# Complex-state attention of an audio tower: two-frame blocks summed in 64-row quadrants, half of the drive tables on exchanged lanes, values in fp32

## The chip, the cores and the metric

The kernel runs on all 8 NeuronCores of one Trainium2 chip, one batch element on each core, with no traffic between cores. The metric is the device time of the slowest core. A NeuronCore has five engines with in-order instruction queues of their own, which are tied together by semaphores: PE (TensorE, matmul), DVE (VectorE), ACT (ScalarE), POOL (GpSimd) and SP (SyncE, which here only issues DMAs). PE writes only to PSUM, which has 8 banks of 512 fp32 columns on 128 partitions; POOL works on SBUF.

## The reference

The network has nine layers over 367 frames of 128 channels. Only the second, the attention with a complex state, is touched:

```python
q = (x @ wq_w.T + wq_b).reshape(batch, length, H, DQKV)     # H = 8 heads, DQKV = 32
k, v = ...                                                  # likewise
kv = jnp.einsum('blhi,blhj->blhij', k, v)
ph = phazor / mag * jnp.exp(-mag)                           # mag = |phazor|, (H, 32, 32), complex
prog = ph[None] ** t                                        # t = 0 .. length-1
filt = prog * phazor_init[None]
conv = ifft(fft(filt) * fft(kv))[:length]                   # causal convolution over time
conv_with_past = conv + last_conv_init * prog * ph
out_h = jnp.einsum('blhi,blhij->blhj', q, conv_with_past.real)
out = out_h.reshape(batch, length, 256) @ wout_w.T + wout_b
```

So each of the 8 x 32 x 32 pairs (i, j) of a head has a complex state that is multiplied by ph at each frame, to which k_i v_j (times a complex constant) is added, and whose real part is weighted with q_i and summed over i.

## The kernel before

**Layout.** A lane is one pair (i, j) of one head. 128 lanes (the 32 i of 4 j) fill the partitions of a tile; a head has TILES = 8 tiles, all heads LANE_TILES = 64. Time is cut into SPANS = 8 spans of SPAN = 46 frames. A step n is one span c of one head h (n = 8h + c); there are 64 steps. Two heads are a pair, whose tables are built together.

**One step.** The rotation of the state is taken out with tables, so that a real recurrence is left: POOL multiplies u = k v with the drive table (L704, 2 parts x 8 tiles x 46 frames = 736 elements on each partition). DVE runs one tensor_tensor_scan for each part, real and imaginary (L807, 8 x 48 = 384 elements with two start terms for each tile), from SBUF state and PSUM decays into PSUM. DVE turns the result back with the turn table (`turn`, L778), makes the start terms of the next span (carry, L813), makes one tile of u for a later head (`make_u`, L771, 12 tiles ahead) and multiplies the sum of the step before with q (`with_q`, L787). PE adds the two parts with an identity (`add_parts`, L520) and, twice in a head, sums z over i (`sum_rows`, L535, four tiles to four 32-column groups of the array).

**Values.** v has to be repeated 32 times onto lanes. PE makes the rows of v (L494, L501), ACT cuts them into three bf16 parts (L608), and a bf16 matmul spreads them (`fill_v`, L511).

**Tables.** For the pair after next or the next one POOL and ACT build the turn table by doubling: POOL the four small levels (L107 to L124), ACT the products of the levels 16 and 32 (L130) and of the drive table (L145, with phz_init), POOL the sums of each (L123, L124, L151) and the carries (L156 to L159). The first pair is built on POOL (tiles 0 to 7, during the layer before) and on DVE (tiles 8 to 15).

**What sets the order.** All queues are written out by hand. POOL's drive writes into `state`, two heads deep with 8 spans each: it may be up to 16 steps ahead of PE (`wait_from(pool, z_ready, n - 2 * SPANS + 1)`). On ACT the products of a table stand in the same queue as the copies of k and q that PE waits for, and PE's `fill_q(h + 1)` at span 2 waits until ACT has read k of head h + 2:

```python
def fill_q(h):
    pe.wait_ge(k_read, min(h + 2, HEADS))
```

Each layer is a block with a barrier of all engines at its end; weights come by DMA from SP, one layer early.

## Time and profile before

| | us |
|---|---|
| median of 2 runs | 702.94 (700.08 and 705.80) |
| profiled execution | 702.37 |
| its span, slowest core (core 4) | 700.6 |
| spans of the cores | 695.6 to 700.6 |
| PE busy | 519.3 (74%) |
| DVE busy | 530.2 (76%) |
| ACT busy | 307.0 (44%) |
| POOL busy | 238.6 (34%) |

The attention layer lies between 26 and 283 us of the span; the rest of the span is not touched by the change. A view of the profile gives the start and the duration of instructions; the duration of a row with xN is that from the first start to the last end. A matmul in fp32 leaves two records, one for each of its passes, so that x4 is two matmuls.

### The profile page before, as it was taken

Reading aid. Unit: us, or ns where it says so; the run is one execution under the profiler, and the core shown is the slowest. Engines: PE = TensorE matmul, PEld = TensorE weight load, DVE = VectorE, ACT = ScalarE, POOL = GpSimd, SP = SyncE. Lnnn points to the kernel's source line nnn. Section 1 sums busy time; section 2 is a strip of 40 time slices with the busy share of each in tenths; the row PEclk is TensorE's granted clock in tenths of the full one; section 3 lists DMA queues with packets and bytes.
Section 4 is the critical chain, followed back from the end, with each engine's and each line's share of the span. In section 5 each row is a group of like instructions: output and inputs, shape, how many; then the busy total and the mean of one; then the engine's idle time right before and its main releaser. Section 6 shows DMA issues by size and latency. Waiting matters only on the chain. (4 is left out here: it accounts for less than half of the span.)

```text
span 700.6 us, 7479 instructions; the slowest of 8 cores (695.6 to 700.6 us)
## 1 busy us (share of the span) xinstructions
PE 519.3 (74%) x2298; PEld 286.1 (41%) x2298; DVE 530.2 (76%) x977; ACT 307.0 (44%) x678; POOL 238.6 (34%) x261
## 2 busy tenths in 40 slices
PE   6767667675666767897277678997998366667997
PEld 3423323232222332554043335776744211126776
DVE  6679999999999998464999995588252899933311
ACT  4354554533540000425455561532113598864441
POOL 5796693694745420200456660221200000000000
PEclk9877999999997769998589999999669755559999
DMA  5300000000000000570000000000420000000000
GB/s 124 117 7 0 0 1 0 0 1 1 0 1 0 0 0 1 164 221 0 0 2 0 1 0 1 2 0 1 152 91 1 0 1 0 1 0 1 1 1 11
DMA packets 8122, 15.90 MB, mean 23 GB/s; under 512 B 3889, under 2 KB 6674, under 8 KB 7314
## 3 DMA queue, kind: packets, MB, share of 16 engines
q1 hardware_dynamic: 8082, 15.42, 7.6%
q8 instruction: 18, 0.29, 0.2%
q14 instruction: 22, 0.18, 0.1%
HBM read 15.23 MB, written 0.19 MB: 22 GB/s over the span
## 5 line engine op out<-in xcount | busy, mean ns | idle before, releaser
L520 PE MATMUL ps<-phz_state,ident 128*128 128x368 f32 x256 | 110.8, 561 | 21.5 <-DVE phz_z L787 20.5
L704 POOL TENSOR_TENSOR phz_state<-phz_u,phz_drive 128x736 f32<-128x736 f32 x64 | 101.4, 1614 | 44.8 <-DVE phz_u L771 41.7
L807 DVE TENSOR_TENSOR_SCAN ps<-ps,phz_state 128x384 f32<-128x384 f32 x128 | 115.4, 948 | 0.1
L520 PEld LDWEIGHTS ps<-phz_state,ident 128*128 128x128 f32 x256 | 49.8, 215 | 60.7 <-issue 31.1
L1795 PE MATMUL ps<-wave_wav,wave_pick 128*32 128x367 f32 x256 | 42.8, 819 | 33.9 <-ACT wave_wav L1818 33.9
L1144 POOL TENSOR_TENSOR ssm_h<-ssm_u,ssm_b_lane 128x734 f32<-128x734 f32 x32 | 51.6, 1616 | 32.0 <-DVE ssm_hc L1210 17.9
L511 PE MATMUL ps<-phz_v_parts,phz_to_lanes 96*128 96x367 bf16 x64 | 21.9, 356 | 54.1 <-DVE phz_u L771 54.1
L778 DVE TENSOR_TENSOR phz_state<-ps,phz_turn 128x736 f32<-128x736 f32 x64 | 59.2, 925 | 2.2
L1218 DVE TENSOR_TENSOR_SCAN ssm_h<-ps,ssm_h 128x734 f32<-128x734 f32 x32 | 53.7, 1680 | 1.9 <-POOL ssm_h L1144 1.5
L1077 PE MATMUL ps<-ssm_hc,ident 128*128 128x367 f32 x128 | 47.2, 493 | 0.0
L1304 PEld LDWEIGHTS ps<-moe_w,moe_hid 128*128 128x128 f32 x384 | 45.2, 192 | 3.8 <-issue 0.5
L1304 PE MATMUL ps<-moe_w,moe_hid 128*128 128x128 f32 x384 | 45.4, 275 | 0.3 <-DVE moe_acc L1456 0.3
L1907 POOL MEMSET win_mask<- 128x256 f32 x1 | 0.3, 313 | 126.8 <-issue 126.8
L1294 PE MATMUL ps<-normed,moe_w 128*128 128x367 f32 x128 | 42.6, 476 | 0.5 <-DVE normed L402 0.5
L130 ACT ACTIVATE phz_prod<-phz_turn 128x32 f32<-128x32 f32 (+1 forms) x192 | 41.5, 307 | 1.2 <-POOL phz_turn L124 1.1
L1347 ACT ACTIVATE moe_hid<-ps,moe_b 128x367 f32<-128x367 f32 x64 | 33.6, 564 | 19.2 <-PE ps L1294 18.2
L511 PEld LDWEIGHTS ps<-phz_v_parts,phz_to_lanes 96*128 96x128 bf16 x64 | 6.1, 99 | 85.6 <-DVE phz_u L771 74.1
L771 DVE SCALAR_TENSOR_TENSOR phz_u<-ps,phz_vb,phz_k_rep 128x367 f32<-128x367 f32 x64 | 37.3, 592 | 4.3 <-PE ps L511 4.3
L1812 ACT ACTIVATE wave_wav<-wave_idx,wave_minus_pi 128x2208 f32<-128x2208 int32 x16 | 34.2, 2135 | 6.1 <-DVE wave_idx L1872 6.1
L1795 PEld LDWEIGHTS ps<-wave_wav,wave_pick 128*32 128x32 f32 x256 | 9.6, 159 | 66.0 <-ACT wave_wav L1818 42.5
L787 DVE TENSOR_TENSOR phz_z<-ps,phz_q_rep 128x368 f32<-128x368 f32 x64 | 34.1, 533 | 2.7 <-PE ps L520 2.6
L608 ACT CAST phz_v_parts<-ps 32x367 bf16<-32x367 f32 x24 | 10.9, 456 | 54.6 <-PE ps L504 46.9
(427 smaller groups left out, 983.1 us busy)
## 6 DMA issues: line engine op xcount, KB each, us to landing
moe_w<-in_moe_w SPq DMA_DIRECT2D x4, 2048.0 KB
moe_w<-in_moe_w SPq DMA_DIRECT2D x2, 1024.0 KB, 6.5
phz_wk<-in_wk_w SPq DMA_DIRECT2D x1, 512.0 KB
phz_wq<-in_wq_w SPq DMA_DIRECT2D x1, 512.0 KB
moe_gamma<-in_moe_gamma SPq DMA_DIRECT2D x1, 512.0 KB
moe_b<-in_moe_b SPq DMA_DIRECT2D x1, 512.0 KB
tok_w<-in_tok_kernel SPq DMA_DIRECT2D x1, 256.0 KB, 4.0
ssm_w_in<-in_ssm_w_in SPq DMA_DIRECT2D x1, 256.0 KB, 2.5
```

The lines of the kernel that those rows point to most:

```text
L130: ins = self.nc.scalar.activation(self.products(c, m)[:, :, tile, :], self.turn[:, :, tile, 0:m], ACT.Copy, scale=self.turn[:, c, tile, n ...
L520: ins = nc.tensor.matmul(g.ps[:, Z_BANK, 0:TILES * SPAN].rearrange("p (a c) -> p a c", c=SPAN), g.ident[:, :], state[h % 2][:, part, c, :, ...
L704: ins = nc.gpsimd.tensor_tensor(state[h % 2][:, :, c, :, TERMS:], u[h % 2][:, :, c * SPAN:(c + 1) * SPAN].unsqueeze(1).broadcast_to(shape) ...
L771: stt(u[h % 2][:, t, 0:FRAMES], g.ps[:, v_bank(n), 0:FRAMES], g.vbias[:, n:n + 1], k_rep[h % 2][:, :], ALU.add, ALU.mult).then_inc(u_done, 1)
L778: tt(state[h % 2][:, :, c, :, TERMS:], scanned_state()[:, :, :, TERMS:], g.turn_tab[pair % TABLES][:, :, side * TILES:(side + 1) * TILES, ...
L807: nc.vector.tensor_tensor_scan(g.ps[:, STATE_BANK + part, 0:SCANNED], decays(h), mine, 0.0, ALU.mult, ALU.add).then_inc(scanned, 1)
L1077: ins = nc.tensor.matmul(g.ps[:, Y_BANKS[k], 0:FRAMES], g.ident[:, :], hc[st % RING][:, k, :], start=(st == 0), stop=(st == states - 1))
L1144: nc.gpsimd.tensor_tensor(h[st % 4][:, :, :], u[:, :, :], b_lane[st % RING][:, :].unsqueeze(1).broadcast_to([DIM, parts, FRAMES]), ALU.mul ...
L1218: nc.vector.tensor_tensor_scan(flat, d_a[st % sides], flat, 0.0, ALU.mult, ALU.add).then_inc(scanned, 1)
L1294: nc.tensor.matmul(g.ps[:, k, 0:FRAMES], w.w1[:, e, k * DIM:(k + 1) * DIM], x[:, 0:FRAMES], start=True, stop=True).then_inc(up_ready, 1)
L1304: ins = nc.tensor.matmul(out, hid[e % 2][:, k, c * DIM:(c + 1) * DIM], w.w2[:, e, k, :], start=(k == 0), stop=(k == inner - 1))
L1795: ins = nc.tensor.matmul(g.ps[group * rows:(group + 1) * rows, SUM_BANK, 0:FRAMES], g.wave_pick[:, part, n * rows:(n + 1) * rows], wav[b % ...
```

## The change

What the changed kernel does, part by part:

- **Two-frame blocks.** The scan runs over blocks of 2 frames: 23 blocks and 2 start terms for each of 2 parts x 4 tiles, 200 elements, twice (L833 to L837 of the changed kernel's `scan`), with the squared decay. Its drive is the sum of the two frames of a block, which PE now makes ahead of the scan (`add_blocks`), and it reads that sum in PSUM. `turn` reads each block twice. The part of the newest frames that the block state lacks (the same frame, and for odd frames the one before) is added apart, for four heads together: POOL multiplies q and k (`near_keys`), PE sums them (`sum_near`), DVE multiplies with v, and two more matmuls for each group go into the projection.
- **Quadrants.** `add_blocks` and `add_parts` are 8 matmuls each, with 64 rows, 64 columns of the identity and 184 columns. Half of the tiles (CROSSED) change sides on the way, in `add_blocks` and back in `add_parts`, so that the four quadrants of the array work on two banks.
- **Drive tables.** For the crossed half the table is needed on exchanged lanes: SP copies it between the two halves of the partitions by DMA (`cross`), two DMAs for each pair. The even and odd frames of a block have constants of their own (`starts`), so the products on ACT are 32 instructions of 46 elements in place of 16 of 92 for each half of a table.
- **State.** `state` (16 spans) is gone: `driven` and `back` have two buffers each, so POOL may be at most two drives ahead of `add_blocks`. The state has a PSUM bank of its own; the decays are in SBUF. The carries are made on DVE straight into PSUM, as two instructions, after `add_blocks` of the next step. On DVE `with_q` stands ahead of `make_u`, the carry last.
- **Values.** The bf16 parts are gone: ACT lays the columns of wv out once for each head (`lay_values`, three copies), and `fill_v` is one fp32 matmul of them with the frames.
- **Loads.** phz_part_rows goes; the bias of v comes in three DMAs with runs of 16 bytes; 11 more DMAs (near_loaded) follow.
- **Tables in time.** Turn tables get one more operation after level 32 (`late_turns`, 736 elements) after the carries. The sums of the drive table stand after span 6, not after span 7.

```diff
     def drive_products_by_tile(self, tiles):
         for tile in tiles:
             for c in range(2):
-                at = self.mine.start + tile
-                ins = self.nc.scalar.activation(self.products(c, SPAN)[:, :, tile, :], self.turn[:, :, tile, :], ACT.Copy,
-                                                scale=self.g.init[:, c, at:at + 1])
+                for p in range(STRIDE):
+                    at = self.mine.start + tile
+                    ins = self.nc.scalar.activation(self.in_block(self.products(c, SPAN), p)[:, :, tile, :],
+                                                    self.in_block(self.turn, p)[:, :, tile, :], ACT.Copy,
+                                                    scale=self.g.starts[:, c, p, at:at + 1])
...
+            def add_blocks(n):
+
+                pe.wait_ge(drive_done, n + 1)
+                wait_from(pe, scanned, n)
+                for p in range(STRIDE):
+                    for x in range(2):
+                        for side in range(2):
+                            rows = slice(side * HALF, (side + 1) * HALF)
+                            to = 1 - side if x else side
+                            ins = nc.tensor.matmul(rows_of_blocks()[to * HALF:(to + 1) * HALF, x, :, :, TERMS:], g.ident[rows, rows],
+                                                   driven[n % 2][rows, :, x * HALF_TILES:(x + 1) * HALF_TILES, p:SPAN:STRIDE], start=(p == 0),
+                                                   stop=(p == STRIDE - 1))
+                ins.then_inc(paired, 1)
...
             for n in range(steps):
                 h, c = divmod(n, SPANS)
+                if n + 1 < steps:
+                    add_blocks(n + 1)
+                add_parts(n)
                 if n + LEAD + 1 < LANE_TILES:
                     fill_v(n + LEAD + 1)
-                add_parts(n)
                 if c == 1 and h + 2 < HEADS:
                     fill_k(h + 2)
                 if c == 2 and h + 1 < HEADS:
                     fill_q(h + 1)
-                if c in (2, 4) and h:
-                    begin = (c - 2) // 2 * COLUMNS
+                if c == 3 and h % HEAD_GROUP == 0:
+                    fill_v_rep(h // HEAD_GROUP)
+                if h % HEAD_GROUP == HEAD_GROUP - 1:
+                    if c == 4:
+                        sum_same(h // HEAD_GROUP)
+                    if c == 6:
+                        sum_last(h // HEAD_GROUP)
+                if c in (3, 5) and h:
+                    begin = (c - 3) // 2 * COLUMNS
                     sum_rows(h - 1, by_column[begin:begin + COLUMNS])
...
             for h in range(HEADS):
...
+                if h + 2 < HEADS:
+                    lay_v(h + 2)
                 if builds and side:
                     table_products(pair + 1, 2, 1)
                 if h + 2 < HEADS:
                     read_k(h + 2)
...
-                wait_from(pool, z_ready, n - 2 * SPANS + 1)
+                    pool.wait_ge(crossed[crossing_of(h) % 2], 32 * (crossing_of(h) // 2 + 1))
+
+                wait_from(pool, paired, n - 1)
...
-                            tables.level_sums(n).then_inc(levels_ready, 1)
+                            ins = tables.level_sums(n)
+                            if n == LARGE_LEVELS[-1]:
+                                done(ins)
+                                done(tables.carries())
+                                ins = tables.late_turns()
+                            ins.then_inc(levels_ready, 1)
                     drive(h, c)
-                if builds and side:
-                    products_of(pair + 1, len(LARGE_LEVELS))
-                    tables.drive_sum(0)
-                    tables.drive_sum(1)
-                    done(tables.carries())
+                    if c == 0 and h == 0:
+                        near_weights()
+                    if c == 1:
+                        near_keys(h)
+                    if c == SPANS - 2 and builds and side:
+                        products_of(pair + 1, len(LARGE_LEVELS))
+                        tables.drive_sum(0)
+                        tables.drive_sum(1).then_inc(drives_ready, 1)
...
+            def scan(n):
+                for x in range(2):
+                    ins = nc.vector.tensor_tensor_scan(
+                        g.ps[:, STATE_BANK, x * SCANNED:(x + 1) * SCANNED],
+                        decays[n // SPANS % 2][:, x, :, :, :].rearrange("p k a c -> p (k a c)"),
+                        g.ps[:, BLOCK_BANK + x, 0:SCANNED], 0.0, ALU.mult, ALU.add)
+                ins.then_inc(scanned, 1)
```

The order of PE in the middle of a head, spans 1 and 2 of head 1. Before (L511 is `fill_v`, L520 `add_parts`, L482 and L488 the rows of k and q, L535 `sum_rows`):

```order
L511 MATMUL ps<-phz_v_parts,phz_to_lanes 128x367
L520 MATMUL ps<-phz_state,ident 128x368 x2
L482 MATMUL ps<-normed,phz_wk 128x367
L511 MATMUL ps<-phz_v_parts,phz_to_lanes 128x367
L520 MATMUL ps<-phz_state,ident 128x368 x2
L488 MATMUL ps<-normed,phz_wq 128x367
L535 MATMUL ps<-phz_z,phz_row_pick 32x367 x4
```

The same place in the changed kernel, up to span 3 (L552 is `add_blocks` of the next step, L567 `add_parts`, L540 `fill_v`, L524 and L532 k and q):

```order
L552 MATMUL ps<-phz_driven,ident 64x8x23 x8
L567 MATMUL ps<-phz_back,ident 64x184 x8
L540 MATMUL ps<-normed,phz_v_lanes 128x367
L524 MATMUL ps<-normed,phz_wk 128x367
L552 MATMUL ps<-phz_driven,ident 64x8x23 x8
L567 MATMUL ps<-phz_back,ident 64x184 x8
L540 MATMUL ps<-normed,phz_v_lanes 128x367
L532 MATMUL ps<-normed,phz_wq 128x367
L552 MATMUL ps<-phz_driven,ident 64x8x23 x8
L567 MATMUL ps<-phz_back,ident 64x184 x8
```

Each step has got eight quadrant matmuls for the blocks of the next step, which stand behind L532 (the row of q) of the step before.

The order of POOL over head 1 while the tables of the second pair are finished. Before (L704 is the drive, L123 and L124 the level sums, L151 the drive table's sums):

```order
L704 TENSOR_TENSOR phz_state<-phz_u,phz_drive 128x2x8x46 x3
L710 COPY phz_state<-phz_first_terms 128x2x8x2
L123 TENSOR_TENSOR phz_turn<-phz_prod 128x16x14
L124 TENSOR_TENSOR phz_turn<-phz_prod 128x16x14
L704 TENSOR_TENSOR phz_state<-phz_u,phz_drive 128x2x8x46 x7
L151 TENSOR_TENSOR phz_drive<-phz_prod 128x736 x2
L156 TENSOR_TENSOR phz_carry<-phz_turn,phz_r 128x16
```

The same in the changed kernel (L778 is the drive, L127 and L128 the level sums, L175 to L178 the carries, L144 `late_turns`, L803 and L804 `near_keys`, L169 the drive table's sums, L111 the begin of the next pair's table):

```order
L128 TENSOR_TENSOR phz_turn<-phz_prod 128x16x14
L175 COPY phz_carry<-phz_turn 128x16
L176 COPY phz_carry<-phz_turn 128x16
L177 COPY phz_carry<-phz_turn 128x16
L178 TENSOR_SCALAR phz_carry<-phz_turn 128x16
L144 TENSOR_TENSOR phz_turn<-phz_turn,phz_r 128x736
L778 TENSOR_TENSOR phz_driven<-phz_u,phz_drive 128x736
L803 TENSOR_TENSOR phz_last_k<-phz_q_rep,phz_k_rep 128x183
L804 TENSOR_TENSOR phz_same_k<-phz_q_rep,phz_k_rep 128x367
L778 TENSOR_TENSOR phz_driven<-phz_u,phz_drive 128x736 x5
L169 TENSOR_TENSOR phz_drive<-phz_prod 128x2x2x184 x2
L778 TENSOR_TENSOR phz_driven<-phz_u,phz_drive 128x736
```

The carries and `late_turns` now stand between the drives of spans 0 and 1, and the drive table's sums ahead of the drive of span 7.

The order of ACT around the products of the drive table, heads 0 and 1. Before (L145 are the products, L613 the read of k, L619 that of q, L626 the decays, L608 a part of v):

```order
L145 ACTIVATE phz_prod<-phz_turn,phz_init 128x2x46 x16
L626 COPY ps<-phz_r 128x8x45
L608 CAST phz_v_parts<-ps 32x367
L145 ACTIVATE phz_prod<-phz_turn,phz_init 128x2x46 x16
L613 ACTIVATE phz_k_rep<-ps,phz_kb 128x367
L619 ACTIVATE phz_q_rep<-ps,phz_qb 128x367
```

The same in the changed kernel (L161 are the products, L700 the decays, L427 and L431 `lay_values`, L685 the read of k):

```order
L161 ACTIVATE phz_prod<-phz_turn,phz_starts 128x2x23 x32
L700 COPY phz_decays<-phz_r 128x8x23 x2
L427 COPY phz_v_lanes<-phz_wv 128x512
L431 COPY phz_v_lanes<-phz_wv 128x4x64 x2
L161 ACTIVATE phz_prod<-phz_turn,phz_starts 128x2x23 x32
L685 ACTIVATE phz_k_rep<-ps,phz_kb 128x367
```

Between the level that POOL finishes and the read of k there are now 64 products in place of 32, and three copies for v.

## Rows read from the trace of the kernel before

**Rows 1.** The page, 40 slices of the span: busy tenths of DVE, PE's granted clock.

```profile
DVE  6679999999999998464999995588252899933311
PEclk9877999999997769998589999999669755559999
```

**Rows 2.** Stretches: start and end, length, busy us of each engine (instructions), PE clock, DMA.

```profile
150.00:175.00 25.00, 15.40 (x51) 6.58 (x50) 24.76 (x41) 10.65 (x44) 15.85 (x15) 1.00 0.00 1
```

**Rows 3.** Timeline of DVE over one step: start us, us, line, operation, output<-input, idle before.

```profile
155.90 1.80 DVE L807 TENSOR_TENSOR_SCAN ps<-ps,phz_state 128x384 f32<-128x384 f32 x2
157.73 0.92 DVE L778 TENSOR_TENSOR phz_state<-ps,phz_turn 128x736 f32<-128x736 f32 x1
158.57 0.18 DVE L813 TENSOR_TENSOR phz_state<-ps,phz_carry 128x32 f32<-128x32 f32 x1
158.67 0.59 DVE L771 SCALAR_TENSOR_TENSOR phz_u<-ps,phz_vb,phz_k_rep 128x367 f32<-128x367 f32 x1
159.18 0.53 DVE L787 TENSOR_TENSOR phz_z<-ps,phz_q_rep 128x368 f32<-128x368 f32 x1
159.62 1.80 DVE L807 TENSOR_TENSOR_SCAN ps<-ps,phz_state 128x384 f32<-128x384 f32 x2
```

**Rows 4.** The page's costliest groups: the scans of this layer and of a later one.

```profile
L807 DVE TENSOR_TENSOR_SCAN ps<-ps,phz_state 128x384 f32<-128x384 f32 x128 | 115.4, 948 | 0.1
...
L1218 DVE TENSOR_TENSOR_SCAN ssm_h<-ps,ssm_h 128x734 f32<-128x734 f32 x32 | 53.7, 1680 | 1.9 <-POOL ssm_h L1144 1.5
```

**Rows 5.** Timeline of PE: three steps of this layer, one at its end, one later.

```profile
92.89 1.48 PE L520 MATMUL ps<-phz_state,ident 128*128 128x368 f32 x4 [0.21 <-DVE phz_z L787]
94.29 0.82 PE L535 MATMUL ps<-phz_z,phz_row_pick 128*32 128x367 f32 x8
...
157.44 0.78 PE L501 MATMUL ps<-normed,phz_wv 128*96 128x367 f32 x2
...
254.43 2.79 PE L520 MATMUL ps<-phz_state,ident 128*128 128x368 f32 x4 [0.72 <-DVE phz_z L787]
...
276.16 0.52 PE L535 MATMUL ps<-phz_z,phz_row_pick 128*32 128x184 f32 x8
...
506.38 0.89 PE L1573 MATMUL ps<-att_k,att_q 32*128 32x367 f32 x4
```

**Rows 6.** Timeline of POOL, heads 1 and 2: level sums, drives, next pair's tables.

```profile
63.77 0.68 POOL L123 TENSOR_TENSOR phz_turn<-phz_prod 128x224 f32<-128x224 f32 x1 [3.11 <-ACT phz_prod L130]
...
65.05 11.04 POOL L704 TENSOR_TENSOR phz_state<-phz_u,phz_drive 128x736 f32<-128x736 f32 x7
81.50 3.44 POOL L151 TENSOR_TENSOR phz_drive<-phz_prod 128x736 f32<-128x736 f32 x2 [5.42 <-ACT phz_prod L145]
...
85.75 0.24 POOL L107 COPY phz_turn<-phz_unit 128x32 f32<-128x32 f32 x1
...
92.22 1.61 POOL L704 TENSOR_TENSOR phz_state<-phz_u,phz_drive 128x736 f32<-128x736 f32 x1
```

**Rows 7.** Groups by shape, POOL: line, shapes, count, busy us, mean ns, idle before.

```profile
L136 POOL TENSOR_TENSOR phz_prod<-phz_turn,phz_init 128x736 f32<-128x736 f32 x2 | 2.8, 1422 | 0.1
...
L831 POOL TENSOR_TENSOR moe_aff_rest<-moe_aff_t,moe_aff_parts 96x367 f32<-96x367 f32 x1 | 0.9, 877 | 0.1
```

**Rows 8.** Timeline of ACT: products of the drive table and of level 32.

```profile
71.43 4.30 ACT L145 ACTIVATE phz_prod<-phz_turn,phz_init 128x92 f32<-128x92 f32 x16
...
114.04 3.43 ACT L130 ACTIVATE phz_prod<-phz_turn 128x28 f32<-128x28 f32 x16
```

**Rows 9.** Waits of 48 to 275 us: in total, times, longest.

```profile
POOL phz_state L704 <- DVE phz_u L771: 41.7, 4, 16.9
```

**Rows 10.** Timeline at the layer's start: POOL's last instruction before it, DVE's start, the third scan.

```profile
25.89 0.20 POOL L159 TENSOR_TENSOR phz_carry<-phz_turn,phz_neg_r 128x8 f32<-128x8 f32 x1
...
26.46 0.06 DVE L753 MEMSET phz_q_rep<- 128x1 f32 x1 [1.40 <-PEq L181]
...
51.72 1.80 DVE L807 TENSOR_TENSOR_SCAN ps<-ps,phz_state 128x384 f32<-128x384 f32 x2
```

423 lines of the change are left out of this document (258 added, 165 removed).

## The prediction

> **What bounds the kernel now.** I read the spans of the cores first, then the page's 40 slices: DVE is near full from the second slice to the fifteenth, and PE's granted clock lies mostly at the upper of its two levels (2.4 GHz), with slices that fall towards 1.2 GHz [rows 1]. That stretch is the layer that is changed. The busy time by stretches says the same: of 25 us DVE works 24.76, PE 15.40, POOL 15.85, ACT 10.65 [rows 2]. Then the timeline of DVE over one step [rows 3]: two scans at 155.90, turn at 157.73, carry at 158.57, u at 158.67, z at 159.18, the next scans at 159.62. From start to start that is 1.83 + 0.84 + 0.10 + 0.51 + 0.44 = 3.72 us with nothing between, and the 64 steps are this layer's time. POOL has so much lead that it mostly waits for room, 41.7 us at four places [rows 9]. So DVE's own work is the bound; POOL's and ACT's table work is hidden by POOL's lead of up to 16 steps.
>
> **DVE's step after.** A scan of 734 elements takes 1680 ns, one of 384 takes 948 [rows 4]: 2.09 ns an element, so 563 ns for 200. Each of the two scans gets 0.385 us shorter: 1.83 becomes 1.06. Turn, u and z have the same elements and the same kinds of operands: 0.84 + 0.51 + 0.44. There are two carries; the first takes its slot of 0.10, the second has to land before the scan that reads it, its 0.18 [rows 3] and about 0.04, as between the end of the scans (157.70) and turn: 0.32 together. The step is 1.06 + 0.84 + 0.44 + 0.51 + 0.32 = 3.17 us, 0.55 less. From the third scan on there are 62 steps (the last twelve have no u, with the same difference): **-34.1 us**.
>
> **PE's step after.** The trace has no 64 by 64 quadrant. Nearest are four matmuls to four column groups: with 184 columns 0.52 us for all, with 367 columns 0.82, where one fp32 matmul of 367 columns over all 128 columns of the array takes 0.78 [rows 5]. So column groups run at once; and two matmuls of 367 columns on different rows take 0.89 [rows 5], so row groups do too. Eight quadrant matmuls of 184 columns are two rounds of four: 0.82 at best, 0.9 as I take it. The upper end is no overlap at all: 1472 columns where two matmuls with 736 take 1.48 [rows 5], 2.96 us. I take 0.9, since both directions overlap in the rows. fill_v becomes fp32: 0.78. Let S be the start of a step's scans. add_blocks goes from S+1.1 to S+2.05; the carry, queued on DVE behind turn, z and u, wants it at S+2.85. add_parts waits for z (S+2.45), fill_v for u (S+2.95), and PE is free at S+4.1, where the next scans end at S+4.23. Where a row of k or q (0.78) or `sum_rows` (0.82) follows, add_blocks ends 0.7 later, still within its 0.8. So PE costs nothing while its clock is up.
>
> **POOL's lead.** A drive takes 1.58 (seven in 11.04) [rows 6]. It may start when add_blocks three steps back has ended, 7.5 us ahead of its scans, so it ends 5.9 ahead; it must end 1.3 ahead (0.95 for add_blocks, the rest for the start terms). A lead of 4.6 us is all that hides table work, and every drive afterwards wins back 1.6.
> - After the last level at span 1 of an odd head: sums 1.35, carries 0.8 (from the end of L151 to L107), `late_turns` 736 elements, 1.42 [rows 7] to 1.6: 3.7 us, hidden. near_keys (0.88 for 367 elements [rows 7], some 0.5 for 183) is hidden by what was won back.
> - After span 6: the drive table's sums, 3.44, leave 1.1; one drive wins 1.6; then the small levels of the next pair, 6.47 from L107 to the drive [rows 6]; one more drive wins 1.6: the scans of heads 2 and 4 start 2.2 late: **+4.4 us**.
> - The crossing DMAs are issued 8 us ahead of the drive that waits for them: nothing, if they land within 4.
>
> **ACT's queue.** Sixteen products of 92 elements take 4.30, of 28 elements 3.43 [rows 8]: 0.269 and 0.214 each, so 0.23 for 46 elements and 7.3 us for 32. In an odd head POOL frees them at S0-2.2 (S0: its first scans; 5.9 less 3.7). Then come 7.3, decays 0.55, `lay_values` 1.2, 7.3 again, and the read of k (0.57): S0+14.8. PE reaches `fill_q` at span 2, S0+6.3+4.1 = S0+10.4, and waits 4.4. Behind it stands add_blocks of span 4: ready at S0+16.5, wanted at S0+12.4. Heads 1, 3 and 5: **3 x 4.1 = +12.3 us**. Before, POOL's lead and half as many products hid this. Likewise in heads 0 and 4 `fill_v_rep` at span 3 waits for the read of q, which stands behind 3.43 us of products whose level POOL sums 1.9 us after that span's scans begin: add_blocks ends 1.7 late in head 0, in head 4 (with `sum_rows` too) 2.3: **+4.0 us**.
>
> **Start and end.** POOL's last instruction ahead of the layer ends at 26.09, and DVE starts at 26.46 [rows 10]: POOL ends the block. It gets `late_turns` on 8 tiles (0.9) and four products for two (0.6 more): 1.7 later with the waits. Then 0.6 more for the second half's products, `near_weights` 2.6 and near_keys 1.4 between the first drives; against that the values' parts no longer hold u up. Worked forward, the third scan starts at 53.3 in place of 51.72 [rows 10]: **+1.6**. DVE gets four products with v: **+1.8**. At the end the shorter last step (-1.3) and four more matmuls ahead of the projection (+1.0): **-0.3**.
>
> **Clock.** At the lower level the same four records take 2.79 for 1.48 [rows 5]. Then quadrants take 1.7 and fill_v 1.4, PE needs 4.4 to 4.8 and a step lasts about 1.4 longer. The bounds are 0 and, if a fifth of the steps is slow as the clock row suggests [rows 1], 18 us; PE is busier in each step than before, so I take three steps: **+4**.
>
> **Sum.** -34.1 + 4.4 + 12.3 + 4.0 + 1.6 + 1.8 - 0.3 + 4 = -6.3. The span of 700.6 becomes 694.3; with the 1.8 around it (702.37 - 700.6) 696.1. The profiled execution stands 0.6 below the median of the runs shown, less than they differ: I predict **696**.
>
> **The rivals.**
> - *The stalls are hidden* (0.31). If ACT's products or POOL's sums reach PE in time, 20.7 us of stalls and the clock's 4 go: about 672. For it speaks that ACT is busy 10.65 of 25 us only [rows 2]; against it, that the waits are ones of order, not of load. Half of the stalls gone gives 686; this case is what lies under 689.
> - *PE falls to the low clock, or overlaps in pairs only* (0.11, the other side). In pairs, eight quadrants take about 1.7 (two rounds of what 0.89 paid [rows 5]): PE's step is 4.5, and 60 steps x 1.3 give about 760, with some stalls covered. At the low clock it decides from 16 slow steps on (21 / 1.4): 717. Against it: both kinds of overlap are in the rows.
> - *Each change of tiling costs PE* (0.06). At 94.29 the column-tiled matmuls start 0.08 before the full ones end (92.89 + 1.48) [rows 5]; were the array emptied instead, it would cost about the 0.17 by which a matmul of 0.78 exceeds its two passes. PE's work in a step is 0.9 + 0.9 + 0.78 + 0.4 (k, q, `sum_rows` spread over eight steps) = 2.98; two changes make 3.3, 0.15 above DVE's 3.17: 9 us, 705. The Trainium skill (TensorEngine Tiling (Array Packing), Key Properties) says that changing the tiling mode drains TensorE; by this rule the time is 705, by the row 696.
> - *No overlap* (0.04). PE's step is 7.1: 60 x 3.9 on top, about 930.
> - *The forecast*, with its own range 689 to 705 (0.48).
>
> **How the numbers follow.** The measurement can tell about 2%, 14 us, from no change. Faster by more is under 689: 0.31. Within it: the forecast and the case of the tiling changes, 0.54. Slower, over 717: 0.15. The range leaves out 0.1 on each side: down to 676, which most of the case without stalls reaches, up to 718.
>
> **What would show it.** DVE's scans at 0.56 and a step of 3.17 between stalls; eight L552 or L567 within 0.9; in heads 1, 3 and 5 a wait of DVE's carry for add_blocks of about 4 us, and the read of k on ACT behind 64 products; waits at the start of heads 2 and 4. Quadrants one after another, or scans not shorter, would make it wrong.

## The result, and the profile of the changed kernel

The changed kernel takes 718.8 us (median) where the kernel before takes 701.0 in the same series: 1.0247 times before, 95% interval 1.0223 to 1.0272. It is slower; 696 was forecast. The ratios here and below leave out executions in which a die was disturbed (of e1 so few were left that two times stand in place of a ratio); the kernel before stood at 701 to 710 us in the series of the experiments, so the ratio says more there than the time.

One number made from the traces helps: the start of the add to `hidden` with which the layer ends, as the median over the eight cores. I call it the layer's end. It moved from 281.0 us to 297.3, so the whole loss (16.3, where the span grew by 15.1) lies in this layer.

The page of the changed kernel, DVE and PE's clock in 40 slices, against [rows 1]:

```profile
DVE  6666949884967699665799999378553699953311
PEclk9789898998999899999759999999787855559999
```

DVE is no longer full from the second slice to the fifteenth; the clock is no lower than before. The stretch of [rows 2]:

```profile
150.00:175.00 25.00, 16.65 (x174) 8.26 (x169) 15.30 (x36) 12.48 (x50) 14.07 (x18) 0.88 0.07 17
```

DVE works 15.30 of 25 us where it worked 24.76. No engine took its place as the bound: all four idle. The step itself, on DVE's timeline, is what was forecast, and one that follows it isn't. These rows are of head 1 on the slowest core, core 1, and answer to [rows 3] (L877 are the scans, L892 `turn`, L922 `with_q`, L872 `make_u`, L901 the carry):

```profile
89.28 1.04 DVE L877 TENSOR_TENSOR_SCAN ps<-phz_decays,ps 128x200 f32<-128x200 f32 x2
90.35 0.93 DVE L892 TENSOR_TENSOR phz_back<-ps,phz_turn 128x736 f32<-128x736 f32 x1
91.19 0.53 DVE L922 TENSOR_TENSOR phz_z<-ps,phz_q_rep 128x368 f32<-128x368 f32 x1
91.64 0.59 DVE L872 SCALAR_TENSOR_TENSOR phz_u<-ps,phz_vb,phz_k_rep 128x367 f32<-128x367 f32 x1
92.15 0.26 DVE L901 TENSOR_TENSOR ps<-ps,phz_carry 128x16 f32<-128x16 f32 x2
92.44 1.04 DVE L877 TENSOR_TENSOR_SCAN ps<-phz_decays,ps 128x200 f32<-128x200 f32 x2
...
100.47 0.26 DVE L901 TENSOR_TENSOR ps<-ps,phz_carry 128x16 f32<-128x16 f32 x2 [5.07 <-PE ps L552]
100.76 1.04 DVE L877 TENSOR_TENSOR_SCAN ps<-phz_decays,ps 128x200 f32<-128x200 f32 x2
101.84 0.93 DVE L892 TENSOR_TENSOR phz_back<-ps,phz_turn 128x736 f32<-128x736 f32 x1
102.68 0.53 DVE L922 TENSOR_TENSOR phz_z<-ps,phz_q_rep 128x368 f32<-128x368 f32 x1
107.19 0.60 DVE L872 SCALAR_TENSOR_TENSOR phz_u<-ps,phz_vb,phz_k_rep 128x367 f32<-128x367 f32 x1 [3.98 <-issue]
```

From 89.28 to 92.44 a step is 3.16 us. At 100.47 and 107.19 DVE has waited, first 5.07 us for PE's sums (L552), then 3.98 before the first u of head 3. Who holds it, on the timelines of ACT, PE and POOL at the same place:

```profile
89.43 7.44 ACT L161 ACTIVATE phz_prod<-phz_turn,phz_starts 128x46 f32<-128x46 f32 x32
96.78 0.55 ACT L685 ACTIVATE phz_k_rep<-ps,phz_kb 128x367 f32<-128x367 f32 x1
97.37 1.59 PE L532 MATMUL ps<-normed,phz_wq 128*128 128x367 f32 x2 [3.83 <-ACT phz_k_rep L685]
98.90 1.51 PE L552 MATMUL ps<-phz_driven,ident 64*64 64x184 f32 x16
100.51 1.61 POOL L778 TENSOR_TENSOR phz_driven<-phz_u,phz_drive 128x736 f32<-128x736 f32 x1 [6.96 <-PE ps L552]
102.08 3.46 POOL L169 TENSOR_TENSOR phz_drive<-phz_prod 128x736 f32<-128x736 f32 x2
105.50 1.60 POOL L778 TENSOR_TENSOR phz_driven<-phz_u,phz_drive 128x736 f32<-128x736 f32 x1
```

The first wait is the forecast one: ACT's products, then the read of k, then PE's q fill, then the blocks. The second was not forecast. `make_u` of a head's first tile waits until POOL's drive of span 7 two heads back has read the u buffer. That drive is the row at 105.50; it ends at 107.10, and u starts at 107.19. It came late because POOL, with two `driven` buffers, could start the drive of span 6 only when PE had added the blocks of span 4 (100.41), and because the drive sums stand between the two drives. Profile rows of DVE's waits, from 40 us to 300:

```profile
DVE phz_u L872 <- issue: 22.5, 5, 6.7
DVE ps L901 <- PE ps L552: 20.0, 7, 5.9
...
DVE phz_u L872 <- POOL phz_driven L778: 4.0, 1, 4.0
```

22.5 + 4.0 = 26.5 us stand before the first u of heads 2 to 7, once in each of heads 0 to 5 (5.76, 3.98, 2.05, 3.97, 6.74, 3.99), and 20.0 before the carry. Together 46.5 us, where the steps had given 34. Of the 20.0, 16.4 are the forecast waits of heads 1, 3 and 5; the other four are of 0.86, 1.27, 0.65 and 0.87 us, late in heads 0 to 3. They come from PE at the lower clock behind the late u, as in head 1:

```profile
107.85 1.59 PE L540 MATMUL ps<-normed,phz_v_lanes 128*128 128x367 f32 x2 [3.63 <-DVE phz_u L872]
...
112.03 1.59 PE L540 MATMUL ps<-normed,phz_v_lanes 128*128 128x367 f32 x2
...
114.59 0.89 PE L552 MATMUL ps<-phz_driven,ident 64*64 64x184 f32 x16
```

```profile
115.54 0.26 DVE L901 TENSOR_TENSOR ps<-ps,phz_carry 128x16 f32<-128x16 f32 x2 [1.27 <-PE ps L552]
```

The drive for these blocks had ended at 107.10; PE came to them late. PE's side, against [rows 5]; the last three rows are of a stretch without waits:

```profile
90.22 0.78 PE L524 MATMUL ps<-normed,phz_wk 128*128 128x367 f32 x2
90.93 0.88 PE L552 MATMUL ps<-phz_driven,ident 64*64 64x184 f32 x16
91.87 0.85 PE L567 MATMUL ps<-phz_back,ident 64*64 64x184 f32 x16
92.66 0.58 PE L540 MATMUL ps<-normed,phz_v_lanes 128*128 128x367 f32 x1
...
125.58 0.88 PE L540 MATMUL ps<-normed,phz_v_lanes 128*128 128x367 f32 x2
126.30 0.78 PE L524 MATMUL ps<-normed,phz_wk 128*128 128x367 f32 x2
127.01 0.89 PE L552 MATMUL ps<-phz_driven,ident 64*64 64x184 f32 x16
```

Eight quadrant matmuls take 0.85 to 0.88 us at the upper clock (granted 1.00 from 90.2 to 92.7), and 1.51 in the row at 98.90 above, behind PE's wait of 3.83 us (granted 0.50 from 97.4 to 100.4). The start of the layer on the core of [rows 10]:

```profile
26.20 0.06 DVE L853 MEMSET phz_q_rep<- 128x1 f32 x1 [0.60 <-PEq L200]
...
46.39 1.26 DVE L872 SCALAR_TENSOR_TENSOR phz_u<-ps,phz_vb,phz_k_rep 128x367 f32<-128x367 f32 x2 [0.32 <-PE ps L540]
49.54 0.25 DVE L911 COPY ps<-phz_first_terms 128x16 f32<-128x16 f32 x2 [1.89 <-PE ps L552]
49.90 1.04 DVE L877 TENSOR_TENSOR_SCAN ps<-phz_decays,ps 128x200 f32<-128x200 f32 x2
...
55.76 1.04 DVE L877 TENSOR_TENSOR_SCAN ps<-phz_decays,ps 128x200 f32<-128x200 f32 x2
```

The third scan comes at 55.76, 4.0 us after that of [rows 10].

### The profile page after: what moved, and what is told of

The parts are those of the page before. It is cut to its first block and busy times, and to the rows that moved or that the text cites. A ratio compares the mean times of both kernels' runs of the same rounds, so it can differ in the third digit from the quotient of the medians.

```text
span 715.7 us, 11527 instructions; the slowest of 8 cores (710.3 to 715.7 us)
## 1 busy us (share of the span) xinstructions
PE 544.4 (76%) x4134; PEld 316.7 (44%) x4134; DVE 497.7 (70%) x1059; ACT 324.2 (45%) x778; POOL 260.6 (36%) x283
## 5 line engine op out<-in xcount | busy, mean ns | idle before, releaser
L778 POOL TENSOR_TENSOR phz_driven<-phz_u,phz_drive 128x736 f32<-128x736 f32 x64 | 103.3, 1619 | 90.1 <-PE ps L552 86.5
L540 PE MATMUL ps<-normed,phz_v_lanes 128*128 128x367 f32 x128 | 61.1, 570 | 21.8 <-DVE phz_u L872 21.5
L567 PE MATMUL ps<-phz_back,ident 64*64 64x184 f32 x1024 | 57.6, 341 | 17.6 <-DVE phz_z L922 17.0
L1936 PE MATMUL ps<-wave_wav,wave_pick 128*32 128x367 f32 x256 | 42.8, 819 | 34.2 <-ACT wave_wav L1959 34.2
L877 DVE TENSOR_TENSOR_SCAN ps<-phz_decays,ps 128x200 f32<-128x200 f32 x128 | 66.5, 565 | 2.5
L552 PE MATMUL ps<-phz_driven,ident 64*64 64x184 f32 x1024 | 62.0, 359 | 8.1 <-DVE ps L877 4.8
L892 DVE TENSOR_TENSOR phz_back<-ps,phz_turn 128x736 f32<-128x736 f32 x64 | 59.2, 925 | 2.2
L872 DVE SCALAR_TENSOR_TENSOR phz_u<-ps,phz_vb,phz_k_rep 128x367 f32<-128x367 f32 x64 | 37.8, 593 | 31.3 <-issue 22.5
L552 PEld LDWEIGHTS ps<-phz_driven,ident 64*64 64x64 f32 x1024 | 37.0, 143 | 47.6 <-issue 30.0
L161 ACT ACTIVATE phz_prod<-phz_turn,phz_starts 128x46 f32<-128x46 f32 x192 | 44.6, 327 | 23.6 <-POOL phz_turn L144 23.6
L567 PEld LDWEIGHTS ps<-phz_back,ident 64*64 64x64 f32 x1024 | 38.0, 141 | 36.0 <-DVE phz_back L892 28.6
L540 PEld LDWEIGHTS ps<-normed,phz_v_lanes 128*128 128x128 f32 x128 | 21.8, 208 | 43.2 <-DVE phz_u L872 28.7
```

What stands on the lines that cost most here:

```text
L540: nc.tensor.matmul(g.ps[:, v_bank(n), 0:FRAMES], g.v_lanes[h % 2][:, t, :], g.normed[:, 0:FRAMES], start=True, stop=True).then_inc(v_fille ...
L552: ins = nc.tensor.matmul(rows_of_blocks()[to * HALF:(to + 1) * HALF, x, :, :, TERMS:], g.ident[rows, rows], driven[n % 2][rows, :, x * HAL ...
L567: ins = nc.tensor.matmul(out[to * HALF:(to + 1) * HALF, :].rearrange("p (a c) -> p a c", c=SPAN), g.ident[rows, rows], back[n % 2][rows, x ...
L778: nc.gpsimd.tensor_tensor(driven[n % 2][:, :, :, :], u[h % 2][:, :, c * SPAN:(c + 1) * SPAN].unsqueeze(1).broadcast_to(shape), g.drive_tab ...
L877: ins = nc.vector.tensor_tensor_scan(g.ps[:, STATE_BANK, x * SCANNED:(x + 1) * SCANNED], decays[n // SPANS % 2][:, x, :, :, :].rearrange(" ...
L892: tt(back[n % 2][:, :, :, :, :].rearrange("p x k a (m q) -> p x k a m q", q=STRIDE), blocks, turns, ALU.mult).then_inc(turned, 1)
```

## The experiments

Theory A: the short lead of POOL (two `driven` buffers) holds DVE's u and PE's sums. Theory B: the 32 products ahead of the k read on ACT. Rival R: the waits only pass a fixed lateness on, so that removing one feeds the next. Rival S: the quadrants, the fp32 values or the start cost the time. The waits in the table are DVE's before u (L872) and before the carry and the first terms (L901, L911) from 51 us on, on the slowest core of the profiled run.

```
kernel                     times before (95%)      layer's end   before u   carry, terms
before                     1                        281.0         0          0
changed                    1.025 (1.022 to 1.027)   297.3        26.5       20.0
e1  LEAD 10                (705.5, 707.8 us)        286.3         0         35.4
e2  driven 4               0.975 (0.971 to 0.978)   263.1         0.6        7.5
e3  k and q read first     1.026 (1.023 to 1.030)   295.3        41.7        3.5
e4  ... in even heads too  1.014 (1.011 to 1.017)   289.3        34.1        4.1
e5  driven 3               0.983 (0.978 to 0.989)   264.8         0.2       12.8
e6  driven 4, LEAD 10      0.995 (0.990 to 0.999)   275.6         0         21.3
e7  driven 4, order of e4  1.007 (1.002 to 1.012)   283.8        27.5        4.3
e8  before, short lead     1.008 (1.004 to 1.012)   285.3         4.6        0
e9  16 products            1.002 (1.001 to 1.004)   281.2        24.1        3.9
e10 q fill late            1.011 (1.004 to 1.019)   286.0        27.2        5.7
e11 driven 4, q fill late  0.977 (0.973 to 0.980)   262.0         7.2        4.5
e12 driven 6, q fill late  0.977 (0.975 to 0.980)   263.2         7.2        4.2
e13 u 3                    1.009 (1.005 to 1.012)   284.9         0         31.3
e14 drive sums last        1.024 (1.017 to 1.031)   297.0        21.3       24.2
e15 driven 4, 16 products  0.963 (0.957 to 0.969)   252.8         0          0.6
e16 e8, drive sums first   1.010 (1.007 to 1.014)   287.2         8.3        0
e17 driven 4, u 3, q late  0.972 (0.969 to 0.976)   257.3         0          4.9
e18 driven 4, u 3          0.982 (0.979 to 0.986)   263.5         0         11.1
```

**POOL's lead: e2, e5, e12.**

```
-    driven = [... for p in range(2)]         # e5: 3, e2: 4
+    driven = [... for p in range(4)]
-    wait_from(pool, paired, n - 1)           # e5: n - 2
+    wait_from(pool, paired, n - 3)
```

> The changed kernel with four driven buffers instead of two, so POOL may run three spans ahead of PE's sums and not one; LEAD as in the change. Theory A: the drive of span 7 of head h can be issued after the blocks of span 3, before VectorE comes to make_u after the scan of span 4, and the stalls on the small level builds at heads 2 and 4 (3.65 us) lose their cause too; the parts of heads 0 and 4 that wait for the q read stay. 718.8 - 22 - 3.5 = 693, range 688 to 704. Rival R (POOL has no time to run ahead, it is the bound of its stretches): over 712. Rival S (start and quadrants): 715 to 719.

> The changed kernel with three driven buffers: the dose between the change (two, 718.8) and e2_ring4 (four, 683.0). Theory A (the loss is POOL's short lead, of which VectorE's first u of a head and ScalarE's late k read are two effects): one step of lead more lets the drive of span 7 start after the blocks of span 4 are added, about one step of 3.16 us earlier, so a wait of L872 of under 3 us goes and one of 6 keeps about 3: 6 heads x 3 = 18 of the 36 us at most, 700, range 690 to 706. Rival T (the gain of four buffers comes from something else, the layout or the buffers' reuse by PE, and not from the lead): the same as four, 683, or the same as two, 718.

Four buffers alone turn 1.025 into 0.975: 36 us where I had expected 26, and the kernel is faster than before. DVE's waits in e2:

```profile
DVE ps L901 <- PE ps L552: 7.5, 6, 2.9
...
DVE phz_u L872 <- issue: 0.6, 3, 0.2
```

The waits fell by 38.4 us and the layer's end by 34.2. Three buffers give nearly as much (264.8), more than the half that I expected. By itself that is close to what I had written for rival T, a cause other than the lead. Against T stand POOL's own waits for PE's blocks, which fall with each buffer (81.6 us with two, 42.1 with three, 11.1 with four), and that beyond what covers the drive of span 7 more lead has nothing left to gain: the wait before u is 0.2 us with three. So Theory A holds, and it took most of B's waits with it: POOL's turn tables come earlier, so ACT's products of head 1 end at 89.7 in place of 96.9. Rival S falls as the cause of the loss, as quadrants, fp32 values and start are all still there.

**The first u of a head: e1, e13, e6.** e1 shortens LEAD, e6 does so with four `driven` buffers, and e13 gives u a third buffer:

```
-    LEAD = TILES + 4                         # e1, e6
+    LEAD = TILES + 2
-    u = [... for p in range(2)]              # e13
+    u = [... for p in range(3)]              # u[h % 3]
-    wait_from(dve, drive_done, (h - 1) * SPANS)
+    wait_from(dve, drive_done, (h - 2) * SPANS)
```

> The changed kernel with LEAD = TILES + 2 instead of TILES + 4, so that VectorE makes the first lane tile of head h+2 after the scan of span 6 of head h and no longer after that of span 4. Theory A (the change costs time because this make_u waits on VectorE for POOL's drive of span 7, which the two-deep driven can't start before the blocks of span 5 are added; 26.5 us of idle VectorE before L872 in the changed kernel's trace): those six waits go to under 0.5 us each, two fewer u are made before the first block (about -2 us), and what is left of the low clock and of the q read inside them stays, 6 to 8 us. In all 718.8 - 26.5 - 2 + 7 = 697, range 692 to 706. Rival R (the waits only hold time that POOL or PE would need anyway, so the next wait takes it over): 712 to 719. Rival S (the start and the quadrant sums cost the time): 715 to 719.

> The changed kernel with three u buffers instead of two; still two driven buffers. Theory A1 (make_u's wait for the drive of span 7 is a cost by itself): the 26.5 us before L872 go. The carry waits of odd heads (16.4 us) stay, and the small levels' stalls at heads 2 and 4, now 0.9 to 1.3 and 0.6 to 0.9 us, grow to about 2.5 each, since VectorE comes 4 us earlier to the blocks of the next head: 718.8 - 26.5 + 5 = 697, 0.996 times before, range 0.988 to 1.004. Theory A2 (POOL's lead alone limits, the wait moves to the next carry): over 1.010.

> e2_ring4 with LEAD = TILES + 2 too. If A holds, no wait for the drive of span 7 is left in e2_ring4 (0.6 us), so the shorter lead of u gains only the start: two u fewer before the first block, each 0.7 to 0.8 us there, -1.5 us, while POOL's drive of span 0 of a head may now wait for the last u (e2_ring4 already shows 7.5 us of POOL before L778 for u): 681.5, range 679 to 686. If the 13 us that LEAD alone gained were apart from POOL's lead, it would add up: 670.

e1 and e13 both take the wait before u away entirely, and both give back part of it at the next carry. e1 was put at 697 and took 705.5 and 707.8. DVE's waits in e13, and POOL's:

```profile
DVE ps L902 <- PE ps L552: 27.9, 9, 5.8
...
POOL phz_driven L778 <- PE ps L552: 69.1, 33, 7.7
```

The waits together fell from 46.5 to 31.3 us, the layer's end by 12.4; so of the 26.5 us less than half is gained by the release of u alone, the rest is POOL's lateness, which shows at whichever wait comes first (rival R for that half). I had given e13 0.996, it took 1.009. With u out of the way the small levels show too, as waits before the first terms of heads 2 and 4:

```profile
111.47 0.25 DVE L912 COPY ps<-phz_first_terms 128x16 f32<-128x16 f32 x2 [1.59 <-PE ps L552]
...
170.74 0.25 DVE L912 COPY ps<-phz_first_terms 128x16 f32<-128x16 f32 x2 [1.84 <-PE ps L552]
```

The changed kernel has no such wait there. The 3.65 us that two of the expectations name as the small levels' are the four carry waits behind PE's lower clock above. e6 missed as well (0.995, where 681.5 us of 701 would be 0.972): with four buffers the shorter LEAD costs 12.5 us of the layer's end, because POOL, now ahead, waits for u at each head's start:

```profile
POOL phz_driven L778 <- DVE phz_u L872: 36.6, 5, 8.7
```

So LEAD is a lead too: what helps one wait starves the next producer.

**ACT's queue: e3, e4, e9, e10.** e3 moves `read_k(h + 2)` and `read_q(h + 1)` ahead of `table_products(pair + 1, 2, 1)`, e4 also `read_q` ahead of `table_products(pair + 1, 1, 0)`:

```
-    if builds and side:                      # e3
-        table_products(pair + 1, 2, 1)
     if h + 2 < HEADS:
         read_k(h + 2)
     if builds and not side:                  # e4: after read_q
         table_products(pair + 1, 1, 0)
     if h + 1 < HEADS:
         read_q(h + 1)
+    if builds and side:
+        table_products(pair + 1, 2, 1)
```

e9 makes the drive products with one activation of 92 elements for each tile and component and leaves out the constants of the odd frames, e10 delays PE's fill:

```
-    for p in range(STRIDE):                  # e9
-        ... activation(... [:, :, tile, p:SPAN:STRIDE] ..., scale=g.starts[:, c, p, at:at + 1])
+    ... activation(products(c, SPAN)[:, :, tile, :], turn[:, :, tile, :], ACT.Copy, scale=g.starts[:, c, 0, at:at + 1])
```

```
-    if c == 2 and h + 1 < HEADS:             # e10
+    if c == (4 if h % 2 else 2) and h + 1 < HEADS:
         fill_q(h + 1)
```

> The changed kernel with ScalarE's read of k of head h+2 and of q of head h+1 ahead of its 32 drive products of the second half (7.45 us) in odd heads. Theory B (PE's fill_q waits in odd heads for that read, and VectorE's carry behind it: 5.07, 5.38 and 5.92 us = 16.4 us): the three waits shrink to under 1 us each, but POOL comes to make_u's drives as late as now, so part of it may come back in the waits of A. 718.8 - 12 = 707, range 702 to 712. Rival B' (the products that come 1 us later make POOL's drive_sum late, and POOL's lead is two buffers): 712 to 719. Rival S: no change, 717 to 720.

> e3_k_first and also, in even heads, ScalarE's read of q of head h+1 ahead of its 24 products of the fourth level, so that PE's v rows of a head group don't wait for it. Theory C (the waits of heads 0 and 4 before make_u, 5.76 and 6.74 us, hold PE's wait for the q read, 2.3 us each, and the rest is A): against e3_k_first -3 to -5 us, so 703, range 698 to 708. If all of these two waits were the drive's of span 7 (A alone): no change against e3_k_first, within 1 us.

> The changed kernel (two driven buffers) with ScalarE's drive products made by 16 activations of 92 elements, as before, instead of 32 of 46; this leaves out the second scale, that of the odd frames of a block, so the drive tables of pairs 1 to 3 have other values. 4.3 instead of 7.45 us each (rows of before and of the changed kernel). Theory B (the change doubled these products, and the k read, PE's q fill and VectorE's carry of odd heads stand behind them): both halves end 6.3 us earlier in all, more than the waits of 5.07, 5.38 and 5.92 us, so the 16.4 us go and the waits of L872 stay: 718.8 - 16 = 703 on a chip where before is at 701, or 1.003 times before; range 0.995 to 1.010 times. Rival (POOL's two buffers are the only limit and take the time back in the next wait, as in e3_k_first): over 1.02 times before.

> The changed kernel with PE's q fill of odd heads after the parts of span 4 instead of span 2; ScalarE's order and its 32 products as in the change. The k read is then over (in the changed kernel it ends at 97.3, and PE would come to the fill at about 98.5), and the products are not moved back as in e3_k_first. Theory B: the three carry waits (16.4 us) go and the drive sums start 5 us earlier because their products end at the same time as now and POOL's drive of span 6 no longer comes later than they: L872 waits as now (about 4 us a head): 703 where before is 701, 1.003 times before; range 0.995 to 1.012. Rival (taken back by POOL's wait for the products): over 1.02.

e3 gained nothing: the carry waits went from 20.0 to 3.5 us, and the waits before u rose from 26.5 to 41.7. POOL's timeline in e3 names the go-between, ACT's later products and the drive sums ahead of the drive of span 7, and DVE's wait for it:

```profile
99.52 3.42 POOL L169 TENSOR_TENSOR phz_drive<-phz_prod 128x736 f32<-128x736 f32 x2 [5.41 <-ACT phz_prod L161]
102.90 1.61 POOL L778 TENSOR_TENSOR phz_driven<-phz_u,phz_drive 128x736 f32<-128x736 f32 x1
```

This is rival B', only that the products come 2.6 us later (92.06 for 89.43) and not 1. e10 and e9 cure the same stall without making the products later, and they bring 11 and 16 us of the layer's end, where the three carry waits were 16.4. e9 met its number (1.002 for 1.003), e10 missed it by 4 us inside its range: it leaves 5.7 us before the carry and 27.2 before u. e4 against e3 brought 0.012 of the time, about 8 us where I had expected 3 to 5: of the waits before u in heads 0 and 4, about 3.8 us each were the q read.

**Four buffers, and then: e7, e11, e12, e15, e17, e18.** They combine the edits above as the table says; e7 and e12 also call `near_weights` after the drive of span 5 of head 0 instead of span 0, which in e12, with six buffers, brought nothing either way (263.2 for e11's 262.0).

> e2_ring4 with ScalarE's orders of e4_q_first (k and q read ahead of the products) and near_weights (2.6 us of POOL) after the drive of span 5 of head 0 instead of span 0. Theory B in its place: with four buffers the wait of POOL's drive_sum for the later products (5.4 us in e3_k_first) lies inside the lead, so what is left of VectorE's carry waits in e2_ring4 (7.5 us, one of 2.87 behind PE's q fill) mostly goes: -5, and -1 at the start: 677, range 674 to 680. Rival B' (POOL late again): 683 or more.

> e2_ring4 with the late q fill of odd heads too. e2_ring4 still has carry waits of 2.87 and 2.71 us and smaller ones, 7.5 in all, of which the fill of the odd heads is 6 or so: its ratio of 0.9746 less 5 of 701 us: 0.967, range 0.962 to 0.974. If these waits are POOL's in another guise: 0.975.

> e11_ring4_q_late with six driven buffers and near_weights (2.6 us of POOL) after the drive of span 5 of head 0. After four buffers POOL waits only 11 us for PE and more often for ScalarE's products (14.9 and 10.2 us) and for u (7.5 us), so two buffers more should bring under 1 us; near_weights 1 us at the start: 0.965, within 0.004 of e11_ring4_q_late. If POOL's lead is still what limits: 0.96 or less.

> Four driven buffers and ScalarE's drive products as 16 activations of 92 elements as in e9_products16 (leaves out the scale of the odd frames, so other values). With two buffers the shorter products brought 15 us. If with four they are covered but for the carry waits of e2_ring4 (7.5 us, of which PE's q fill 5.5): 0.9746 - 0.008 = 0.967 times before, range 0.963 to 0.973. If the two causes add up (36 and 15 us): 0.953.

> Four driven buffers, three u buffers and PE's q fill of odd heads after span 4. If the 7.2 us that e11_ring4_q_late shows before L872 are u's double buffer, they go and nothing waits in their place but the small levels' stalls (1 us each): 0.9765 - 0.009 = 0.967 times before, range 0.962 to 0.972. If they are POOL's lateness behind the products (14.9 us of POOL waiting for them in e11 too), the carries of heads 1, 3 and 5 wait for the same time: 0.975.

> Four driven buffers and three u buffers, q fill as in the change. e2_ring4 has 0.6 us left before L872, so the third buffer can bring no more than that: 0.974 times before, within 0.004. Anything under 0.968 would say that u's release cost time that its wait didn't show.

e7 was my worst miss: 1.007 for 0.966. I thought that a lead of four hides late products. POOL's wait for them (5.4 us each in e3) became twice as long: in head 1 POOL now comes to them 10.1 us earlier than in e3 (83.98 for 94.11) and they end only 4.7 earlier (94.72 for 99.44), and u waits 9.2 us again. The rows of e7:

```profile
94.79 3.42 POOL L169 TENSOR_TENSOR phz_drive<-phz_prod 128x736 f32<-128x736 f32 x2 [10.81 <-ACT phz_prod L161]
```

```profile
DVE phz_u L872 <- issue: 27.5, 3, 9.2
```

e11 and e12 brought nothing (0.977 each, for 0.967 and 0.965), since 7.2 us came up before u; six buffers are no better than four. e17 shows that these 7.2 us were u's double buffer: with the third u the late fill pays (262.0 to 257.3), while the third u alone (e18) leaves the layer's end where it was (263.5), though its ratio, taken on another chip, is 0.007 above e2's, and above the 0.974 within 0.004 that I had given it. The two ratios differ by more than their intervals, so a ratio of one chip tells against that of another only to about 0.007. e15 is the fourth field of the square: the short products bring 16 us of the layer's end with two buffers and 10 with four, so the two causes overlap by a third. It leaves out part of the tables, so of the kernels that compute everything e17 has the earliest layer's end and the lowest ratio, 0.972 for a forecast of 0.967. It can't be told from e2's 0.975; against e18, on the same chip, it is 0.010 lower.

**The mirror: e8, e16, e14.** e8 adds one line to the kernel before, e16 also moves its drive sums; e14 moves those of the changed kernel back.

```
     wait_from(pool, z_ready, n - 2 * SPANS + 1)
+    wait_from(pool, scanned, 2 * (n - 2))    # e8, e16
```

```
-    if c == SPANS - 2 and builds and side:   # e14
+    if c == SPANS - 1 and builds and side:
```

> The mirror: the kernel before with one wait added, that POOL's drive n waits for the scans of step n-3, so its lead is that of the changed kernel (drive of span 7 not before the scan of span 4) and all else stays. Theory A: the first u of heads 2 to 7 now waits for that drive on VectorE, and in odd heads for POOL's drive sums (3.44 us) ahead of it too: 1.5 to 5 us in each of six heads, and the small levels of heads 2 and 4 (6.5 us of POOL between two drives) stall it 1 to 2 us each; 701 + 15 to 30 = 721, range 712 to 733. Rival S (the changed kernel's loss is its own, of the quadrants, fp32 values or crossed lanes): 701 to 704.

> e8_before_short (the kernel before with POOL's lead cut to that of the changed kernel, 1.008 times before) and, too, POOL's drive sums ahead of the drive of span 7, as the change has them. If it is the two together that make VectorE wait for that drive: its waits in heads 1, 3 and 5 grow from 0.8 by 3.46 to about 4.2 us each, as in the changed kernel (4.0), +10 us: 1.023 times before, range 1.016 to 1.028. If the wait is the changed kernel's own (PE's sums between the drive and the scan): 1.008 to 1.012.

> The changed kernel with POOL's two drive sums (3.46 us) after the drive of span 7, as in the kernel before, and not ahead of it. In heads 1, 3 and 5 the drive of span 7 ends 3.5 us earlier and VectorE's wait for it falls from 4 to about 1 us; but at heads 2 and 4 the sums now stand with the small levels (6.5 us) between two drives, so that drive starts no earlier and takes the gain back, and at head 6 the crossing (3 us) isn't covered: 0 to -4 us, 1.021 times before, range 1.015 to 1.028. If the order alone is the cost: 1.010 or less.

The short lead costs the kernel before 4.3 us of the layer's end and not 15 to 30, and with the moved sums 6.2 (1.010, where 1.023 was the forecast and 1.008 to 1.012 the case that the wait is the changed kernel's own). DVE's timeline, head 1, of e8 and of e16:

```profile
91.33 0.60 DVE L772 SCALAR_TENSOR_TENSOR phz_u<-ps,phz_vb,phz_k_rep 128x367 f32<-128x367 f32 x1 [0.73 <-issue]
```

```profile
91.00 0.60 DVE L773 SCALAR_TENSOR_TENSOR phz_u<-ps,phz_vb,phz_k_rep 128x367 f32<-128x367 f32 x1 [1.96 <-issue]
```

The sizes follow from the rows. In e8 the drive of span 7 starts when the scans of span 4 end and takes 1.62; DVE needs 0.94 for turn and carry before it comes to u: about 0.7 to wait. In e16 drive, sums and drive (1.6 + 3.46 + 1.6 = 6.7) run from the end of the scans of span 3, one step of 3.72 and 0.94 earlier than u: 2.0. In the changed kernel PE's sums stand between scan and drive (about 1.0) and a step is 0.56 shorter, which by the same count gives some 1.3 in a plain head and 3.3 in an odd one; the trace has 2.05 and 3.98. In head 2 the blocks stand behind `sum_rows` as well and start at 133.47, 0.75 us after the scans of span 4 end: 1.3 + 0.75. In the odd heads the blocks of span 4 stand behind the row of q; the wait is no leftover of the carry's stall, as e9, without that stall, still has 3.7. e14 gained nothing, as expected: the sums then stand with the small levels between two drives. So the short lead alone doesn't cost 26 us. It does so with what stands on PE between scan and drive: the blocks' sums, the row of q or `sum_rows` ahead of them, and in heads 0 and 4 the wait for the q read. The products twice as long belong to the carry's waits: with the short ones the wait before u is still 24.1 us (e9). No run adds these parts to the kernel before one at a time.

## Why the prediction was wrong

- **DVE's step: right.** 3.17 forecast, 3.16 measured, scans 565 ns on average for 563. The 34 us were gained, on every step between stalls. (I counted 62 steps and the shorter last one again under the end; from the third scan to the last there are 61.)
- **Quadrants and PE's step: right.** 0.9 forecast for eight, 0.85 to 0.88 measured, and the rivals without overlap or in pairs are out.
- **Each change of tiling costs PE: no.** In the rows of PE above the quadrants at 127.01 begin 0.71 us after the row of k does (126.30), and that row, in the same tiling as the one ahead of it, begins 0.72 after it (125.58): the change of tiling adds nothing. Back from quadrants, the full ones at 92.66 begin 0.06 us before the modelled end of the quadrants. The Trainium skill (TensorEngine Tiling (Array Packing), Key Properties) says that changing the tiling mode drains TensorE; in these rows no time for it can be seen, and the 705 us by that rule stood on steps of 3.3 us, where they are 3.16.
- **The stalls of the odd heads: mechanism right, size off.** 3 x 4.1 = 12.3 forecast, 5.07, 5.38 and 5.92 = 16.4 measured. 32 products take 7.44, as taken (7.3); the q fill and the blocks behind it ran at the lower clock (granted 0.50; 1.59 and 1.51 in place of 0.78 and 0.88), 1.4 us that I had not put there. e9 and e10 confirm the chain.
- **Heads 0 and 4: 4.0 forecast.** PE waits 2.26 us for the q read in head 0. It shows in DVE's waits before u, and e4 prices the two at 7.6 (34.1 for 41.7).
- **Small levels: 4.4 forecast, nothing measured.** No wait stands before the first terms of heads 2 and 4. DVE's wait before u, just ahead, covers them: in e13, where it is gone, they show as 1.59 and 1.84.
- **The failed step: POOL's lead.** I wrote "A lead of 4.6 us is all that hides table work" and followed that lead only to PE's `add_blocks`. POOL's drive has a second customer. DVE's `make_u` for a head's first tile waits for the drive of span 7, because u has two buffers, and with LEAD = 12 it comes right after the scans of span 4. With the long lead that wait had never shown, so no row of before had it: there POOL's drives of head 1 end at 76.1 (65.05 + 11.04 [rows 6]), and DVE makes the first u of head 3 at 91.70. The tie between the two engines was in [rows 9], though, which I misread. The 41.7 us name DVE's `make_u` as the releaser, so POOL waited there for its input u and not for room in `state`. In the sum it is the missing term: 26.5 us before u, of which 4.0 were forecast, as the q read's (7.6 by e4), and the other 19 not at all. e2, e1 and e13 show it.
- **Start: +1.6 forecast, +4.0 measured on the same core**, +5.9 as the median of the third scan over the cores (49.8 to 55.7). The first scan stood right behind the last u; now PE's v fill (0.88), blocks (0.88) and the first terms stand between them: 47.65 to 49.90, 2.25 us. The last u itself ends 3.0 later (44.62 to 47.65), and the two shorter steps give 1.2 back. I worked the start forward but did not put these in series. No run was made for it alone.
- **Clock: +4 forecast, 3.65 measured on the slowest core** (0.86, 1.27, 0.65 and 0.87 before the carry) and 0.6 on the core of [rows 10], for another reason than mine: PE isn't slow for being busier. The mean is 0.87 to 0.88, no lower than before, and 0.50 is granted behind PE's waits of 1.7 to 4.7 us for DVE's u and ACT's reads. In e2, where most of these are gone, the mean is 0.884 to 0.891.
- **End: -0.3 forecast, -0.2 measured**, 7.95 us for 8.11 from the last scans to the add.

The sum with what was measured, on the core of [rows 10], whose layer's end moved from 282.64 to 297.35, by 14.7. DVE's waits there from 51 us on:

```profile
DVE phz_u L872 <- issue: 18.4, 4, 6.7
DVE ps L901 <- PE ps L552: 17.8, 5, 5.9
DVE phz_u L872 <- POOL phz_driven L778: 8.0, 2, 4.0
```

These are 44.2 us; +4.0 at the start, 61 steps x -0.56 = -34.2 from the third scan to the last, +0.8 for the products with v, +0.9 at the seven ends of a head, where a step fell only from 3.63 to 3.20 us, -0.2 at the end, and -0.9 for waits before z that the kernel before had and the changed one lacks: +14.6 of the 14.7. The rival "the stalls are hidden" named 672 to 686 and is what the four buffers came near to: 683. I had given slower 0.15, and no rival of mine for slower was the one that came.

## What to carry to other kernels

When a change shortens a producer's ring, list every wait on that producer's semaphore and not only the consumer on the path: a buffer's release is a wait too, and a long lead hides it from the trace of before. A step saved on the bounding engine is worth only what the leads of the others can follow, and each lead (ring, prefetch distance, place in an in-order queue) wants its own count against the new, shorter step. A stall removed by reordering one in-order queue may come back through what was moved behind it; cut the work or lengthen the ring instead.

## What the runs showed that I had not expected

- Three `driven` buffers bring 32.5 of the 34.2 us that four bring to the layer's end: the lead has a sharp threshold here, one buffer wide.
- With four buffers, moving ACT's reads ahead costs 21 us of the layer's end (e7 against e2), where with two the same order gained 8 (e4 against the change).
- Eight fp32 matmuls of 184 columns in 64 by 64 quadrants, 16 records, take 0.85 to 0.88 us, about as one fp32 matmul of 367 columns over the whole array (0.78 to 0.88).
